# A fused convolution and block-fit kernel: another order of its fit stage, its first loads and its last stores

### What does this kernel compute?

```python
def conv_block(x, w1, b1, w2, b2):            # layers 0, 1 and 3
    return conv2d_same(relu(conv2d_same(x, w1, b1)), w2, b2) + x

def fit_layer(x):                             # layer 2
    x_left = pad(x[..., :W - 1], left=1)
    xc = x - x_left
    In_max = abs(xc).max()                    # over all images
    lsb = 2.0 ** (round(log2(In_max / 2.0 ** 7)) + 1.0)
    x1 = round(xc / lsb) * lsb
    d1 = blocks_of_8x8(x1)[0]                 # first image only: [Wb, Hb, 16, 64]
    a1, a2, a3 = d1[:, :, 0:1], d1[:, :, 1:2], ones
    a_base = concatenate([a1, a2, a3], axis=2)
    flat = (a1.max(-1) - a1.min(-1) < 1e-6) & (a2.max(-1) - a2.min(-1) < 1e-6)
    ATA = a_base @ a_base.T                   # the identity where det is 0
    r = a_base.T @ (inv(ATA) @ a_base @ d1.T)
    r1 = round(r / lsb) * lsb
    rr = where(((d1 - r1) ** 2).sum(-1) <= 10.0, r1, d1)
    rr = where(flat, d1, rr)
    return image_of(rr) + x_left
```

### Which lines change?

- Phase A. The first three units' loads are issued from two queues, SyncE (SP) and ACT, without a wait for the clearing; fewer elements are cleared; ACT runs one activation before the first unit. The quantisation scales are worked out at the end of phase A: the maximum is spread over the partitions by a diagonal matrix and a PE matmul in place of a POOL reduction. The first chunk of differences is loaded within the unit loop. The identity matrix is built in phase A.
- Phase Q. DVE does the first chunk's scaling and both of its products; POOL's first product waits for the geometry; half of the flatness goes behind the first chunk's fits. ACT rounds both halves of a fit before it squares, and scales the next chunk between the two. In the last chunk DVE does the second miss, the chunk before is selected between the two halves of the fit, the final select is in halves, and the stores go out on two queues.
- Phase B. The last two units' stores for half of the images are issued by SP.

```diff
 # phase A
+        def load_halves(eng, n, us):
+            for u in us:
+                for p in range(2):
+                    for v in range(2):
+                        q = 64 * u + 32 * p
+                        eng.dma_start(x_rows[q:q + 32, n, v, MIDDLE], pair_rows(x, 0, u, v, 2 * n + p)) \
+                            .then_inc(x_in[n], 16)
 # SP
-            sp.wait_ge(ready, N_READY)
             for n in range(3):
-                load(n, n)
+                load_halves(sp, n, (1,))
...
+                if at == UNITS + ALONE - 1:
+                    for r in range(XR):
+                        sp.wait_ge(d_stored[r], 16 * ((UNITS - 1) // XR))
+                    load_channels(sp, dd, raw, 0, raw_in)
...
-            load_channels(sp, dd, raw, 0, raw_in)
 # POOL
-            pool.memset(y_seam[:, :, :, :], 0.0).then_inc(ready, 1)
-            pool.memset(h_seam[0][:, :, :, :], 0.0).then_inc(ready, 1)
-            pool.memset(h_seam[1][:, :, :, :], 0.0).then_inc(ready, 1)
+            pool.memset(y_seam[:, 0, :, :], 0.0).then_inc(ready, 1)
+            for t in (y_seam[:, 1:2, :, :], h_seam[0], h_seam[1]):
+                pool.memset(t[:, :, :, OFF - 1:OFF + W + 1:W + 1], 0.0).then_inc(ready, 1)
...
-            pool.wait_ge(gmax_ready, 1)
-            pool.partition_all_reduce(gmax[:, 1:2], gmax[:, 0:1], 128, bass.bass_isa.ReduceOp.max) \
-                .then_inc(gmax_ready, 1)
 # PE
+            pe.wait_ge(gmax_ready, 2)
+            pe.matmul(ps[0][:, 0, 0:128], ones[:, :], diag[:, :], start=True, stop=True).then_inc(gmax_spread, 1)
 # ACT
+            for n in range(3):
+                load_halves(act, n, (0,))
             act.wait_ge(ready, N_READY)
+            nc.scalar.activation(bias[:, N_CONV:N_CONV + 1], bias[:, 0:1], ACT.Relu).then_inc(table_loaded, 1)
 # DVE
-            for k in range(2):
-                v.memset(h_rows[k][:, :, :, MIDDLE], 0.0).then_inc(ready, 1)
...
-            dve.wait_ge(gmax_ready, 2)
+            v.tensor_scalar(diag[:, :], ident[:, :], gmax[:, 0:1], None, ALU.mult).then_inc(gmax_ready, 1)
+            v.memset(q[:, 4:5], MAGIC).then_inc(scales_ready, 1)
+            dve.wait_ge(gmax_spread, 1)
+            v.tensor_reduce(gmax[:, 1:2], ps[0][:, 0, 0:128], AX.X, ALU.max).then_inc(scales_ready, 1)
...  (the five operations on q follow, as they stood in phase Q)
 # phase Q, POOL
-            pool.wait_ge(base_ready, 1)
-            product(0, 1)
+            pool.wait_ge(geo_ready, 1)
             chunks(step)
 # ACT
             def step(n, r):
+                round_fit(n, r, 0, HALVES[0])
                 if n + 2 < NCH:
                     scale_raw(n + 2)
-                for half, part in enumerate(HALVES):
-                    act.wait_ge(fit_ready, 2 * n + 1 + half)
-                    affine(fit[:, r, part, :], inv, magic).then_inc(fit_scaled, 1)
-                    act.wait_ge(fit_scaled, 2 * n + 1 + half)
-                    affine(fit[:, r, part, :], lsb, magic_lsb).then_inc(fit_rounded, 1)
-                    if half == 1 and n + 2 < NCH:
-                        quantise_raw(n + 2)
-                    square(n, half, part)
+                round_fit(n, r, 1, HALVES[1])
+                square(n, 0, HALVES[0])
+                if n + 2 < NCH:
+                    quantise_raw(n + 2)
+                square(n, 1, HALVES[1])
 # DVE
+            dve.wait_ge(raw_in, 128)
+            v.tensor_scalar(raw[:, :, :], raw[:, :, :], inv, magic, ALU.mult, ALU.add).then_inc(scaled, 1)
...
-            first_product()
-            flatness()
+            first_products()
+            extremes(0)
             coefficients(0)
             chunks(step)
-            select(NCH - 1, (NCH - 1) % 3)
+            dve.wait_ge(fit_rounded, 2 * NCH)
+            v.tensor_tensor(miss[:, HALVES[1], :], d[:, LAST % 3, HALVES[1], :].bitcast(F32),
+                            fit[:, LAST % 3, HALVES[1], :], ALU.subtract).then_inc(last_miss_ready, 1)
+            select(LAST, LAST % 3)
...
             def step(n, r):
                 fits(n, r, 0)
+                if n == LAST:
+                    select(n - 1, (n - 1) % 3)
                 fits(n, r, 1)
-                if n >= 1:
+                if n == 0:
+                    extremes(1)
+                    flatness()
+                elif n < LAST:
                     select(n - 1, (n - 1) % 3)
-                if n + 1 < NCH:
+                if n < LAST:
                     coefficients(n + 1)
 # phase B
+                if at >= n_units:                                   # SP
+                    store(sp, 0, s - 3, at - 3)
-                    for u in range(2):                              # POOL
+                    for u in range(1 if at >= n_units else 0, 2):
                         store(pool, u, s - 3, at - 3)
```

More of the change, by code:

```diff
@@ L88, in conv, with build_phase_a @@
     return last
-def build_phase_a(nc, x, weights_d, bias_d, mask_d, x2, dd, consts, gmax, raw, raw_in):
+def build_phase_a(nc, x, weights_d, bias_d, mask_d, x2, dd, consts, scales, raw, raw_in):
     groups = x.shape[0] // GROUP
@@ L95, in build_phase_a @@
     weights, bias, mask, mbias, zeros = consts
+    ident, ident_r, q = scales
     XR = 4
@@ L112, in build_phase_a @@
         unit_max = sb("unit_max", [128, groups * (UNITS - 1)])
+        gmax = sb("gmax", [128, 2])
+        ones = sb("ones", [128, 128])
+        diag = sb("diag", [128, 128])
         ps = [ctx.enter_context(nc.psum_tensor(f"ps{k}", [128, 2, W], F32)) for k in range(4)]
@@ L121, in build_phase_a @@
         load_begun = sem("load_begun")
+        table_loaded = sem("table_loaded")
         conv_done = [sem(f"conv_done{k}") for k in range(4)]
@@ L132, in build_phase_a @@
         max_ready = sem("max_ready")
+        ident_ready = sem("ident_ready")
         gmax_ready = sem("gmax_ready")
+        gmax_spread = sem("gmax_spread")
+        scales_ready = sem("scales_ready")
         block = ctx.enter_context(nc.Block())
-        N_READY = 16
+        N_READY = 15
         def steps(eng, step):
@@ L146, in _ @@
             sp.dma_start(weights[:, :, :, :, :], weights_d).then_inc(params_in, 16)
-            sp.dma_start(bias[:, :], bias_d).then_inc(params_in, 16)
+            sp.dma_start(bias[:, 0:N_CONV], bias_d).then_inc(params_in, 16)
             sp.dma_start(mask[:, :], mask_d).then_inc(params_in, 16)
-            sp.wait_ge(ready, N_READY)
             def load(n, at):
@@ L189, in _ @@
             steps(sp, step)
-            for r in range(XR):
-                sp.wait_ge(d_stored[r], 16 * ((UNITS - 1) // XR))
-            load_channels(sp, dd, raw, 0, raw_in)
             n_stored = n_units - groups
@@ L199, in _ @@
             pool.memset(zeros[:, :, :], 0.0).then_inc(ready, 1)
[L200 removed]
+            pool.memset(y_seam[:, 0, :, :], 0.0).then_inc(ready, 1)
             pool.memset(ow[:, :, :, OFF - 1:OFF], 0.0).then_inc(ready, 1)
[L202 to L203 removed]
+            for t in (y_seam[:, 1:2, :, :], h_seam[0], h_seam[1]):
+                pool.memset(t[:, :, :, OFF - 1:OFF + W + 1:W + 1], 0.0).then_inc(ready, 1)
             pool.memset(x_seam[:, :, :, OFF - 1:OFF + W + 1:W + 1], 0.0).then_inc(ready, 1)
+            pool.memset(ident[:, :], 0.0).then_inc(ident_ready, 1)
+            pool.memset(ones[:, :], 1.0).then_inc(ident_ready, 1)
             pool.wait_ge(ready, N_READY)
@@ L237, in _ @@
                 input_seam(n, n, 1)
+            pool.wait_ge(ident_ready, 2)
+            pool.affine_select(out=ident[:, :], in_=ident[:, :], compare_op=ALU.not_equal, fill=1.0,
+                               base=0, pattern=[[-1, 128]], channel_multiplier=1).then_inc(ident_ready, 1)
             def step(s, at, quot):
@@ L326, in _ @@
             steps(act, step)
+            act.wait_ge(ident_ready, 3)
+            nc.scalar.activation(ident_r[:, :], ident[:, :], ACT.Copy).then_inc(ident_ready, 1)
         @block.vector
@@ L390, in _, with build_phase_q @@
             v.tensor_reduce(gmax[:, 0:1], unit_max[:, :], AX.X, ALU.max).then_inc(gmax_ready, 1)
-            dve.wait_ge(gmax_ready, 2)
-def build_phase_q(nc, dd, rr, gmax, raw, raw_in):
+            dve.wait_ge(gmax_ready, 1)
+            dve.wait_ge(ident_ready, 3)
+            v.tensor_scalar(diag[:, :], ident[:, :], gmax[:, 0:1], None, ALU.mult).then_inc(gmax_ready, 1)
+            v.memset(q[:, 4:5], MAGIC).then_inc(scales_ready, 1)
+            dve.wait_ge(gmax_spread, 1)
+            v.tensor_reduce(gmax[:, 1:2], ps[0][:, 0, 0:128], AX.X, ALU.max).then_inc(scales_ready, 1)
+            dve.wait_ge(scales_ready, 2)
+            v.tensor_scalar(q[:, 0:1], gmax[:, 1:2], float(2.0**0.5), None, ALU.mult).then_inc(scales_ready, 1)
+            dve.wait_ge(scales_ready, 3)
+            v.tensor_scalar(q[:, 3:4].bitcast(I32), q[:, 0:1].bitcast(I32), 0x7F800000, None,
+                            ALU.bitwise_and).then_inc(scales_ready, 1)
+            dve.wait_ge(scales_ready, 4)
```

(102 more changed lines are left out.)

5 lines of the change are left out of this document (1 added, 4 removed).

### What does the profiler show before the change?

One profiled execution on the slowest core, in us unless ns is written; L12 is line 12 of the kernel. 1 busy time (PEld: TensorE's weight loads), 2 busy tenths in 40 slices (PEclk: granted clock), 3 DMA queues, 4 the chain that ended last, 5 costly groups with the idle time before them and its releaser, 6 DMA issues. The chain is left out here.

```text
span 4431.5 us, 183640 instructions
## 1 busy us (share of the span) xinstructions
PE 4208.4 (95%) x74464; PEld 2030.6 (46%) x74464; DVE 3605.8 (81%) x4256; ACT 2345.1 (53%) x2130; POOL 2557.1 (58%) x3384
## 2 busy tenths in 40 slices
PE   7999999999999999999999996575999999999998
PEld 2344444467764445555555662232443333444333
DVE  5777777777777777777777776886999999999998
ACT  4555555555555555555555553453666666666664
POOL 3444444444444444444444443673999998999998
PEclk9999999999999999999999997797999999999999
DMA  4555555555555555555555553345777777777776
GB/s 137 164 163 167 167 165 163 167 167 165 163 166 164 152 151 153 154 152 151 153 154 152 150 155 81 86 104 144 251 251 256 251 250 248 251 252 253 253 251 183
DMA packets 439978, 793.38 MB, mean 179 GB/s; under 512 B 103088, under 2 KB 135856, under 8 KB 439856
## 3 DMA queue, kind: packets, MB, share of 16 engines
q1 hardware_dynamic: 324784, 521.95, 39.1%
q0 software_dynamic: 115072, 269.68, 21.5%
HBM read 352.92 MB, written 301.99 MB: 148 GB/s over the span
## 5 line engine op out<-in xcount | busy, mean ns | idle before, releaser
L85 PE MATMUL ps<-h_rows,weights 64*32 64x512 f32 x12288 | 1452.9, 590 | 8.9 <-DVE h_seam L344 8.9
L85 PE MATMUL ps<-h_seam,weights 64*32 64x512 f32 x12288 | 1449.2, 590 | 0.0
L841 POOL DMA_DIRECT2D out<-ow_b x2048 | 1217.2, 601 | 143.0 <-issue 75.1
L344 DVE COPY h_seam<-h_rows 32x1024 f32<-32x1024 f32 x1032 | 706.2, 684 | 611.5 <-ACT h_rows L308 595.3
L218 POOL TENSOR_TENSOR dw<-ow 128x1024 f32<-128x1024 f32 x256 | 483.5, 1889 | 1220.2 <-DVE ow L361 1220.2
L308 ACT ACTIVATE h_rows<-ps,bias_t 128x1024 f32<-128x1024 f32 x508 | 565.8, 1114 | 819.1 <-PE ps L85 795.6
L85 PEld LDWEIGHTS ps<-h_rows,weights 64*32 64x32 f32 x12288 | 569.1, 106 | 626.6 <-issue 570.1
L231 POOL DMA_DIRECT2D x_seam<-x_rows x1030 | 637.1, 624 | 351.3 <-DMA x_rows<-x_in 327.4
L85 PE MATMUL ps<-x_seam,weights 64*32 64x512 f32 x6192 | 734.6, 591 | 26.5 <-DMA x_seam<-x_rows 18.4
L85 PE MATMUL ps_b<-x_seam_b,weights 64*32 64x512 f32 x6192 | 725.6, 589 | 31.5 <-DVE x_seam_b L980 30.2
L85 PE MATMUL ps<-x_rows,weights 64*32 64x512 f32 x6192 | 732.6, 591 | 0.0
(11 more groups left out here) (105 smaller groups left out, 5756.6 us busy)
## 6 DMA issues: line engine op xcount, KB each, us to landing
x_seam<-x_rows POOLq DMA_DIRECT2D x1030, 128.0 KB, 2.8
x_rows<-x_in SPq DMA_DIRECT2D x2048, 64.0 KB, 2.3
layer_rows<-ow SPq DMA_DIRECT2D x256, 512.0 KB, 3.2
left<-layer_rows SPq DMA_DIRECT2D x256, 512.0 KB, 4.1
out<-ow_b POOLq DMA_DIRECT2D x2048, 64.0 KB, 2.7
fit<-layer_rows SPq DMA_DIRECT2D x512, 128.0 KB, 3.9
layer_differences<-dw SPq DMA_DIRECT2D x128, 128.0 KB, 2.9
raw<-layer_differences SPq DMA_DIRECT2D x64, 256.0 KB, 5.7
```

Of the source, the lines that this page charges most:

```text
L85: last = pe.matmul(ps[32 * c:32 * c + 32, a, :], weights[64 * a:64 * a + 64, k, p, kw, :], src[64 * a:64 * a + 64, e, OFF - 1 + kw:OFF - 1 ...
L344: v.tensor_copy(seam[q:q + 32, slot, :, MIDDLE], rows[q:q + 32, r, :, MIDDLE]).then_inc(done, 1)
L841: eng.dma_start(pair_rows(out, g, u, v, m + p), ow[q:q + 32, slot, v, :]) \
```

### How long did it take before?

| | us |
|---|---|
| median of 3 runs (lowest, highest) | 4438.17 (4435.18, 4439.7) |
| the profiled execution | 4433.28 |
| its span in the profile | 4431.5 |
| PE busy | 4208.4 (95%) |
| DVE busy | 3605.8 (81%) |
| POOL busy | 2557.1 (58%) |
| ACT busy | 2345.1 (53%) |

### Faster or slower?

The kernel now needs 1.2% less time.

The changed kernel takes 4386.94 us (median of 4 runs, 4382.76 to 4388.98), against 4438.37 us before (4 runs): a ratio of 0.9884, with a 95% interval of 0.987 to 0.9898, 51.4 us less. The profiled execution took 4388.98 us, with a span of 4387.3 us.

A forecast was written before the change was run, and what follows sets the result against it. The prediction took the convolution phases as bound by PE and unchanged; gains at the fit stage and both ends, 24 + 17 + 4 + 7 + 2 = 54 us, gave 4384 us, range 4366 to 4404 us.

The forecast's parts named there:

- entry: Entry to the fit stage: scaled data 10 us sooner, two geometry operations no longer held 14 us; net about 24 us gained.
- chunks: Fit stage's chunk loop: both halves rounded first, POOL idles less, DVE alone sets the pace; about 17 of 23.6 us gained.
- last chunk: End of the fit stage: a miss on DVE instead of POOL's 4.5 us, a store on two queues; about 4 us gained.
- start: Kernel start: loads issued from about 2 us on two queues, table load off the path; about 7 us gained.
- end: Kernel end: half of the last stores' issues leave POOL's queue; about 2 us gained.
- The strongest way to the other side: Fit stage: POOL's denser products hold one DVE operation in each of seven chunks about 9 us; 63 us lost, 4447 us.

### Why was the prediction right in its time, and where its terms were not?

4384 us were forecast and 4386.94 us measured, a gain of 54 us against 51.4 us. The main cause is the fit stage: with the start and the end put back as before the kernel still took 4396.8 us, 43.1 us less than the kernel before beside it. Runs show two causes in it: small VectorE (DVE) operations no longer wait for whole products of GpSimd (POOL), whose return cost 16.2 us, and POOL no longer stands idle until ScalarE (ACT) has squared a first half, whose return cost 2.1 us in each chunk step. In the traces the fit stage gained in two places: 20.0 us between the maximum and the second chunk's moments, and 22.2 us in the six chunk steps that follow.

That the total fits within 3 us is partly luck. In the profiles the five terms missed by -4.0 us (entry), +5.2 (chunks), -6.5 (last chunk), -7.8 (start) and +4.9 (end), which cancel but for -8.2 us; and 7.2 us of the measured gain lie between the medians and the profiles, in no stretch that can be named.

**The entry: 24 us forecast, 20.0 us measured.** The prediction read two operations of the geometry, the part of the coefficients that depends on the base channels alone, as held for 5.56 and 8.77 us by POOL's products for the next chunk. That was right: they fell to 0.2 us each, and with the products alone let loose ahead of the geometry they took 8.69 and 8.73 us, while the products ran, and the kernel took 4403.15 us, 16.2 us more. In the Trainium skill, "SBUF — State Buffer", section "Who interferes with whom", a VectorE instruction with two SBUF inputs, or in a two-port mode that tensor_scalar can enter, contends with GpSimd for a shared port pair, and whoever starts second waits for the whole instruction; this case's traces agree, 8.7 us for operations of 0.2 us. The base channels were forecast 10 us sooner; they were ready 12.5 us after the maximum's reduction began where it had been 25.3 us, 12.9 us sooner. The spread of the maximum by TensorE (PE) is part of that: with POOL's reduction alone put back the kernel took 4393.41 us, 6.5 us more. The other parts, the early load and the scaling on DVE, were not run apart. DVE's wait for the first sums was forecast to get shorter and went from 5.18 to 6.64 us, though the stretch from the base channels to these sums got 2.7 us shorter. The step that failed is that the flatness, the test for constant base channels, would only be moved: forecast at 7 us behind the first fits, it took 9.5 us there, since its first small operation was held 2.54 us by a POOL miss, and it left a wait where it had stood. With all of it put ahead of the geometry again (and the square back between the roundings) the first moments came 32.8 us after the maximum, where the changed kernel needs 32.2 us, and the second chunk's 6.8 us sooner than in the changed kernel. So this part of the change lost time; the changed kernel with the flatness alone moved ahead was not run.

**The chunk steps: 17 us forecast, 22.2 us measured.** The step named was that ACT rounded the second half of a fit only after squaring the first, so that POOL stood idle between its two misses (a miss is data less rounded fit), and that DVE would set the pace once this was gone. It does: a step takes 30.9 us, nearly without a wait, where it took 34.6 us. The term was too small, and its reason incomplete: of POOL's 93.6 us of idle time before its misses 49 us, eight waits of 6.13 us, stood behind the square. With the square alone put back between the roundings, and the flatness moved out of POOL's way, a step took 32.97 us: POOL's round of 17.8 us products, two misses of 4.5 us and 6.13 us of idle time between them. The other 1.6 us of the 34.6 us are not the square's. They fit the scaling that stood, waiting for its load, ahead of the first rounding: before, POOL waited another 1.39 to 2.12 us for that rounding in five of the six steps, and with the scaling alone put back the kernel took 4391.41 us, 4.5 us more. That the two add up in this way was not run by itself.

**The strongest way to the other side was nearer than it looked.** It was that POOL's denser products would hold DVE operations for about 9 us, in seven chunks. In the changed kernel the products held none. But with the square put back alone, without moving the flatness, the kernel took 4412.01 us, 25.1 us more, of which 18 us were two flatness operations held for 8.72 us each. In the changed kernel POOL has a gap of 0.95 us between a miss and the next product, while ACT finishes the next chunk's differences; the two operations run in it and end 0.4 us before the product starts.

**The last chunk: 4 us forecast to be gained, 2.5 us lost.** From the eighth chunk's moments to phase B it took 58.0 us and takes 60.5 us. The step that failed is that a quicker miss would show. The select of the seventh chunk, 5.7 us, once filled DVE's wait behind the last fit; it now stands ahead of the second half of that fit, and the wait behind it is still there (4.29 us for the rounding and 9.46 us for the sum). From the end of the last fit to the last select it takes 16.0 us, where it took 15.4 us, although the miss takes 2.29 us on DVE in place of 4.51 us on POOL. PE's last sums, of the kernel before and then of the changed one:

```profile
3040.67 3.70 PE L570 MATMUL sum<-miss,ident 128*128 128x512 f32 x8 [0.35 <-ACT miss L541]
```

```profile
2999.43 9.90 PE L609 MATMUL sum<-miss,ident 128*128 128x512 f32 x16 [27.64 <-ACT miss L578]
```

Both halves' sums now stand behind the last rounding, since ACT squares the first half only after it, and they ran in part at the lower clock: a granted 0.50 for the 5 us from 3000 us, after a wait of 27.64 us, where it was 1.00 for the 5 us from 3040 us before. With the square between the roundings and the flatness early the second half's eight alone took 6.44 us, again with a clock of 0.50 for 5 us, and from the end of the last fit to the last select it took 15.1 us: the clock, 2.7 us by these eight, weighs more than the order, 1.0 us. The split store did show: the change of stages behind the last select got shorter, 11.92 to 7.96 us. The costs of the select's place and the gain of the split store were read from the rows, and not run.

**The start: 7 us forecast, 0.8 us lost in the profile.** The loads do begin at about 1 us, the first matmul comes 4.64 us sooner, and ACT's table load of 1.28 us, at 22.70 us before, comes at 8.73 us. The addition on DVE that ends the first unit starts 5.87 us sooner (55.13 us against 61.00 us), near the forecast. The step that failed is that this lead lasts to the end of phase A. At the same addition of later units it is 6.06 us at 1216 us, 3.93 us at 1300 us, 2.84 us at 1472 us, 2.91 us at 2616 us, 0.93 us at 2630 us, and at 2687 us the changed kernel is 0.76 us late; the maximum came at 2702.77 us against 2701.97 us.

One loss, of 0.8 us between 1390 and 1472 us, looks like the change's own: the early load of the first differences falls into the stretch from 1420 to 1440 us, where the share of the DMA engines is 1.01 (0.55 before) and PE stands still for 0.5 us. The larger ones lie where PE stands still for 2 to 3 us and the granted clock afterwards falls, as here near the end of the phase:

```profile
2610.00:2620.00 10.00, 10.00 (x196) 7.39 (x187) 7.58 (x10) 4.98 (x6) 4.12 (x5) 1.00 0.51 143
2620.00:2630.00 10.00, 7.91 (x140) 3.19 (x132) 5.80 (x8) 4.01 (x4) 2.14 (x4) 1.00 0.52 154
```

```profile
2610.00:2620.00 10.00, 9.09 (x164) 4.31 (x149) 7.58 (x10) 4.99 (x6) 3.96 (x5) 1.00 0.52 150
2620.00:2630.00 10.00, 8.51 (x128) 3.53 (x135) 4.00 (x6) 2.95 (x3) 0.06 (x1) 0.83 0.48 146
```

These are stretches of 10 us, of the kernel before and then of the changed one; the columns are length, busy us (and instructions) of PE, weight loads, DVE, ACT and POOL, granted clock, DMA share and GB/s. Between 2610 and 2630 us 292 matmuls ran where 336 had run, about 2 us of work at 196 in an undisturbed 10 us. All six profiles with the new start have a clock of 0.83 to 0.87 in the stretch from 2620 to 2630 us, and both with the old one 1.00. From 1280 to 1300 us it is 0.91 in four of the six, whose maximum came at 2702.77 to 2703.00 us, and 1.00 in the other two, at 2699.41 and 2700.08 us: there 2.6 and 1.9 us of the lead were left. Why the clock falls behind some of these pauses and not behind others stays open.

**The end: 2 us forecast, 6.9 us measured.** Fewer issues on POOL's queue were the right step, mis-sized: with the start and the end put back the stretch from the last sum to the end of the span was 17.9 us, against 10.8 us. POOL was behind with its stores, so that its last stretch of issues shrank from 20 to 12, 9.94 to 5.97 us: 4.0 us. Another 2.9 us passed between the last issue and the end of the span, 8.3 us before and 5.3 us now.

### What carries over to other kernels?

Small VectorE operations with their inputs in SBUF cost little until GpSimd has long operations back to back; then each can wait for a whole one, 8.7 us for 0.2 us here, so put them where GpSimd is idle, and count how much gap they have (0.95 us here). In a loop over several engines, look for the operation on a lightly loaded engine whose wait stands ahead of work that another engine needs: moving a square behind a rounding was worth 2.1 us a step here. Work that fills a wait gains nothing by being moved out of it: here a select of 5.7 us and a flatness test of 9.5 us, of which the first was read from rows alone.

### What did the runs show of the hardware?

- The reduction over partitions on POOL has a row of 0.38 us, but DVE waited 4.31 us for its result, and the change of stages after it took 8.07 us instead of 4.46 us.
- In the profiles whose last stores are all on POOL, two more packets of the instruction queue (31 on q14) were moved than in those with the stores on two queues (29); in the kernel before they lie behind the last data, in the 2.9 us that the changed kernel doesn't have. That they cause it was not tested.
- TensorE's granted clock fell near 2620 us after a pause of PE of 2.1 to 2.5 us in six profiles, to 0.83 to 0.87 over 10 us, and not after pauses of 2.1 and 2.6 us in the two others. What tells these pauses apart was not found.
- Two small DVE operations that followed each other, of 0.2 us each when alone, were held by one POOL product each, 8.69 and 8.73 us in one kernel and 8.72 and 8.72 us in another: one DVE operation got in between two POOL products that followed each other at once.
